# Sixteen result places, copied destinations, eight row places, and one DVE step of layer 0 moved

## The chip, the cores and the metric

One NeuronCore of a Trainium2 chip runs the whole program. The metric is the device time of one execution in microseconds. Engine names are those of the profile: PE is TensorE (PEld its weight loads), DVE is VectorE, ACT is ScalarE, POOL is GpSimd, SP is the engine whose queue issues most DMAs.

## The reference

The input x is 8 batches of 1024 nodes with 128 features, adj is 8 x 1024 x 1024. Four residual steps follow one another, in two layers of a graph part and an expert part:

```python
x = x + gnn0(layernorm(x), adj)     # h = n W + b; hp = leaky_relu(adj h); gate c; c n + (1-c) hp
x = x + ffn0(layernorm(x))          # top 2 of 8 experts, hidden 256, gelu, softmax weights of the two
x = x + gnn1(layernorm(x), adj)     # h = n W + b; hp = prelu(adj h)
x = x + ffn1(layernorm(x))          # top 2 of 8 experts, hidden 512, gelu
```

Each token goes through its two chosen experts only; the two results, weighted, are added to the token.

## The kernel before

Each layer has a graph stage over the 8 batches and an expert stage over 71 tiles of 256 rows (NTILES = 71). In the graph stage PE multiplies the adjacency block with h (L722), ACT copies the sums out, DVE forms hT (hT_evac, two halves per batch), PE turns hT back into rows (hp_rows, L735), DVE combines, normalises and routes. route_2 writes the destinations idx, rows writes the rows' copy and ids. POOL then sends the batch's 1024 x 2 rows to zq in DRAM, sorted by expert, with 16 indirect DMAs per batch (send, L1428); batch_ready waits for both rows and route_2.

In the expert stage SP loads tile i from zq into one of ZRING = 12 places (zr, L429). A place holds the row, its destination (column D) and its weight (column D + 1). PE transposes (turn), multiplies with W1 (up), ACT applies gelu, PE multiplies with W2 (down) and transposes back (turn_back). DVE scales the result by the weight into one of YRING = 8 places ye (y_evac, L1376). POOL scatters it to yq with two indirect DMAs per tile (give_back, L1439), which read the destination from the tile's place in zr. So a zr place is busy until POOL's scatter has landed (y_st), and SP waits for tile i - 12 to be back before it loads tile i. PE's loop in iteration i does turn(i+1), up(i), turn_back(i-3), down(i-2); DVE's does z_evac(i+1) in layer 0 or split(i-1) in layer 1, then y_evac(i-3), then some steps of other work (beside, ahead).

Four of the ye places lie in the last quarter of an adjacency buffer, four in dif. POOL executes in program order: in each layer first the 128 sends, then the 142 scatters. EARLY = 32 and CLEAR = 47: the first 32 tiles can be formed from batches 0 to 4, and tiles up to 46 hold all of their rows. At i = CLEAR + ZRING = 59 SP waits until tiles 0 to 46 are back and starts to load results: in layer 0 for layer 1's batches 0 and 1, in layer 1 for the final sums of batches 0 to 4 (load_last). Behind layer 0's tiles, graph(1) on SP loads the results of batch 2, waits for all tiles and then loads layer 1's second adjacency block, the rows and results of batch 3, and so on. At the very end SP waits for all tiles, loads the results of batches 5 to 7, DVE adds each batch's two results to its rows (L1417, L1419) and ACT's queue stores the outputs (L676).

In layer 0's graph loop DVE's order for a batch b is: route_1(b-1) with h_evac(b+1), then hT_evac(b, 1), then rows(b-1), and in the next iteration route_2(b-1), combine(b), gate(b).

## Time and profile before

| | |
|---|---|
| median of 3 runs | 875.86 us (874.41 to 876.17) |
| the profiled execution | 876.54 us, its span 874.4 us |
| busy: PE, DVE, ACT, POOL | 723.2, 626.1, 511.2, 562.4 us |
| instructions of POOL | 544 |
| DVE busy in each 20 us from 660 to 840 | 15.1 to 17.0 us |
| a row load of SP (L429, 130 KB), issue to landing | 3.1 us, median |
| mean granted TensorE clock | 0.929 of full speed |
| DMA | 175.61 MB, mean 201 GB/s |

The span runs from the first to the last instruction; 2.1 us lie around it. Busy time counts instructions in execution. For POOL it leaves out about 0.30 us between two indirect DMAs, in which it issues the next one, so a share of 64% is nearer to full than it looks.

### The profile page before, as it was taken

Reading aid. Unit: us, or ns where it says so; the run is one execution under the profiler, and the core shown is the slowest. Engines: PE = TensorE matmul, PEld = TensorE weight load, DVE = VectorE, ACT = ScalarE, POOL = GpSimd, SP = SyncE. Lnnn points to the kernel's source line nnn. Section 1 sums busy time; section 2 is a strip of 40 time slices with the busy share of each in tenths; the row PEclk is TensorE's granted clock in tenths of the full one; section 3 lists DMA queues with packets and bytes.
Section 4 is the critical chain, followed back from the end, with each engine's and each line's share of the span. In section 5 each row is a group of like instructions: output and inputs, shape, how many; then the busy total and the mean of one; then the engine's idle time right before and its main releaser. Section 6 shows DMA issues by size and latency. Waiting matters only on the chain.

```text
span 874.4 us, 16136 instructions
## 1 busy us (share of the span) xinstructions
PE 723.2 (83%) x4348; PEld 527.1 (60%) x4348; DVE 626.1 (72%) x2207; ACT 511.2 (58%) x1168; POOL 562.4 (64%) x544
## 2 busy tenths in 40 slices
PE   4899888892958899897899998973959999999950
PEld 3545444451746778786555544532858999999940
DVE  5477777688824446366578899888947888888875
ACT  2255555426736778677624445635747888888830
POOL 0007666667777777777504677777777877777870
PEclk9999999995879999999999999995989999999985
DMA  9549777624125577884397998752114454537627
GB/s 367 226 160 377 289 284 262 259 85 133 50 71 156 157 214 212 258 252 152 114 410 282 365 355 316 268 148 78 45 59 119 132 161 135 168 114 217 194 95 294
DMA packets 97669, 175.61 MB, mean 201 GB/s; under 512 B 14064, under 2 KB 60144, under 8 KB 97584
## 3 DMA queue, kind: packets, MB, share of 16 engines
q1 hardware_dynamic: 79152, 134.71, 46.3%
q0 software_dynamic: 17280, 35.69, 11.6%
q10 hardware_dynamic: 1152, 4.19, 1.2%
q8 instruction: 40, 0.66, 0.3%
q14 instruction: 45, 0.37, 0.1%
HBM read 122.30 MB, written 52.23 MB: 200 GB/s over the span
## 4 chain that ended last, share of the span: by engine, by line
PE 43%; POOL 23%; DVE 10%; issue 10%; DMA 7%; ACT 6%; SPq 0%; POOLq 0%; DVEq 0%; ACTq 0%
POOL zq L1428 15%; PE bank L722 11%; PE bank L841 9%; PE bank L860 9%; POOL yq L1439 8%; PE bank L706 3%; ACT dif L533 2%; ACT n L483 2%; PE bank L870 2%; DMA yq<-dif,zrb 2%; DMA zrb<-zq 2%; PE bank L838 2%; PE bank L691 2%; PE bank L822 2%; PE bank L855 1%
## 5 line engine op out<-in xcount | busy, mean ns | idle before, releaser
L1428 POOL DMA_INDIRECT zq<-zrow,idx x256 | 259.2, 1012 | 205.2 <-DVE idx L1136 126.8
L722 PE MATMUL bank<-adj,h 128*128 128x512 f32 x512 | 240.9, 611 | 1.1 <-DVE h L1069 1.1
L1439 POOL DMA_INDIRECT yq<-adj,zrb x144 | 152.6, 1060 | 43.9 <-issue 39.6
L1439 POOL DMA_INDIRECT yq<-dif,zrb x140 | 150.4, 1074 | 42.7 <-issue 40.2
L722 PEld LDWEIGHTS bank<-adj,h 128*128 128x128 f32 x512 | 94.7, 197 | 91.9 <-issue 90.3
L619 ACT ACTIVATE adj<-bank,b1tab 128x256 f32<-128x256 f32 x284 | 111.6, 475 | 5.9 <-PE bank L841 3.9
L841 PE MATMUL bank<-adj,wmem 128*128 128x256 f16 x852 | 108.4, 279 | 1.2 <-ACT adj L639 1.2
L860 PE MATMUL bank<-adj,wmem 128*128 128x256 f16 x852 | 105.7, 274 | 0.0
L627 ACT ACTIVATE adj<-bank,params 128x256 f32<-128x256 f32 x142 | 67.3, 474 | 56.3 <-PE bank L860 41.6
L1367 DVE TENSOR_TENSOR adj<-adj 128x512 f16<-128x512 f32 x142 | 91.4, 685 | 0.0
L619 ACT ACTIVATE adj<-bank,params 128x256 f32<-128x256 f32 x142 | 59.5, 470 | 51.8 <-PE bank L838 51.2
L860 PEld LDWEIGHTS bank<-adj,wmem 128*128 x852 | 83.8, 98 | 9.6
L841 PEld LDWEIGHTS bank<-adj,wmem 128*128 x852 | 82.2, 100 | 11.1 <-issue 1.5
L838 PE MATMUL bank<-adj 128*128 128x256 f32 x284 | 77.2, 396 | 6.9 <-DVE adj L1357 6.9
L1357 DVE TENSOR_SCALAR adj<-bank,params 128x256 f32<-128x256 f32 x71 | 38.5, 542 | 55.3 <-PE bank L817 55.3
L1376 DVE TENSOR_SCALAR adj<-bank,zrb 128x128 f32<-128x128 f32 x144 | 43.8, 346 | 46.4 <-PE bank L870 45.8
L855 PE MATMUL bank<-adj 128*128 128x256 f32 x284 | 73.6, 382 | 0.0
L1376 DVE TENSOR_SCALAR dif<-bank,zrb 128x128 f32<-128x128 f32 x140 | 42.6, 346 | 38.0 <-PE bank L870 37.5
L870 PE MATMUL bank<-params,adj 128*128 128x128 f32 x284 | 55.3, 277 | 5.0 <-ACT adj L627 2.6
L1364 DVE CAST adj<-adj 128x512 f16<-128x512 f32 x142 | 56.7, 430 | 2.3 <-ACT adj L619 2.2
L838 PEld LDWEIGHTS bank<-adj 128*128 128x128 f32 x284 | 50.5, 198 | 12.9 <-DVE adj L1357 8.6
L483 ACT ACTIVATE n<-xin,ln_m,ln_r 128x128 f32<-128x128 f32 x128 | 50.9, 482 | 9.7 <-DVE std L970 6.5
(213 smaller groups left out, 1076.4 us busy)
## 6 DMA issues: line engine op xcount, KB each, us to landing
adj<-in_adj_dram SPq DMA_DIRECT2D x60, 1024.0 KB, 10.3
zrb<-zq SPq DMA_DIRECT2D x142, 130.0 KB, 3.1
yin<-yq SPq DMA_DIRECT2D x18, 512.0 KB
xs<-x SPq DMA_DIRECT2D x16, 512.0 KB, 7.7
xin<-xs SPq DMA_DIRECT2D x12, 512.0 KB
adj<-yq SPq DMA_DIRECT2D x10, 512.0 KB, 5.0
xin<-in_x_dram SPq DMA_DIRECT2D x8, 512.0 KB, 8.1
zq<-zrow,idx POOLq DMA_INDIRECT x256, 3.6
```

Source lines behind the costliest of these rows:

```text
L483: ins = act.activation(dst[:, t, :], src[:, t, :], ACT.Identity, bias=ln_m[:, i, t:t + 1], scale=ln_r[:, i, t:t + 1])
L619: ins = act.activation(stage[l].h32[k if l else i % 4][:, 256 * c:256 * c + 256], hid_ps[k][c // 2][:, 256 * (c % 2):256 * (c % 2) + 256], ...
L722: ins = pe.matmul(acc[hf][:, :], h[j][:, t, 0:D], adjs[(b + l) % 2][:, t, 512 * hf:512 * hf + 512], start=(t == 0), stop=(t == T - 1))
L838: ins = pe.matmul(o, stage[0].w[i % WRING][:, c * P:c * P + P], zTe[k], start=True, stop=True)
L841: ins = pe.matmul(o, w1q[:, ds(e, 1), w, c * P:c * P + P], zTe[k][:, 256 * v:256 * v + 256], start=(n == 0), stop=(n == 2))
L855: ins = pe.matmul(yT_ps[:, 0:TILE], stage[0].w[i % WRING][:, HID[0] + c * P:HID[0] + c * P + P], stage[0].h32[i % 4][:, 256 * c:256 * c + ...
L860: ins = pe.matmul(yT_ps[:, 0:TILE], w2q[:, ds(e, 1), w, c * P:c * P + P], h16[i % 4][:, v, 256 * c:256 * c + 256], start=(c == 0 and n == ...
L870: ins = pe.transpose(y_ps[:, s * P:s * P + P], yT[i % 2][:, s * P:s * P + P], ident)
L1367: tt_(o[:, 1, 512 * hf:512 * hf + 512], src[:, 512 * hf:512 * hf + 512], o[:, 0, 512 * hf:512 * hf + 512], ALU.subtract).then_inc(y.h16, 1)
L1376: ins = V.tensor_scalar(buf.ye[i % YRING][:, s, :], y_ps[:, s * P:s * P + P], zr[i % ZRING][:, s, D + 1:D + 2], None, ALU.mult)
L1428: pool.indirect_dma_start(out=zq[l], out_offset=bass.IndirectOffsetOnAxis(ap=idx[b % 2][:, t, k:k + 1], axis=0), in_=zrow[b % 2][:, t, k, ...
L1439: pool.indirect_dma_start(out=yq[l], out_offset=bass.IndirectOffsetOnAxis(ap=zr[i % ZRING][:, s, D:D + 1].bitcast(u32), axis=0), in_=stage ...
```

## The change

YRING becomes 16 and ZRING 8. DVE copies each tile's destinations out of zr into dest, a ring of its own with 16 places, just ahead of y_evac's two operations; POOL's scatters take them from there, and y_st has 16 semaphores, one per result place. A zr place is thus free once DVE is done with the tile, and SP waits for y_done of tile i - 8. The 16 result places lie in dif, a new buffer yeb, and in x3 (layer 0), or adjacency memory and n1T (layer 1). For the places in x3, y_evac waits at tiles 7 and 11 of layer 0 until x3 has been stored, and layer 1's first two combines wait until the last scatters out of x3 are back. The waits for results that stood at CLEAR + ZRING stay at i = 59 (LASTS_AT). In layer 0, from batch 2 on, rows(b-1) now comes ahead of hT_evac(b, 1). The scratch zTe and yT of layer 0 move within their buffer.

```diff
--- before.py
+++ after.py
@@ -47,10 +47,11 @@
 EARLY = EARLY_B * NODES * TOPK // TILE - E
 CLEAR = EARLY + (EARLY_B * NODES * TOPK - EARLY * TILE + E * (TILE - 1)) // TILE
 LATE = NTILES - EARLY
+LASTS_AT = CLEAR + 12
 NEXT_HI, NEXT_B1, NEXT_X, NEXT_LN = 39, 51, 59, 66
 XRING, BESIDE = 4, (3, 5)
 WRING = 4
-ZRING, YRING = 12, 8
+ZRING, YRING = 8, 16
 assert EARLY % 8 == 0 and EARLY <= EARLY_B * NODES * TOPK // TILE - (E - 1)
 
 
@@ -126,6 +127,8 @@
         base, tid = sb("base", [P, E]), sb("tid", [P, T * TOPK])
         early = sb("early", [P, 3, E])
         zrb = sb("zrb", [P, ZRING, HALVES, ROW])
+        dest = sb("dest", [P, YRING, HALVES], u32)
+        yeb = sb("yeb", [P, 1024])
 
         xin = [sb(f"xin{i}", [P, T, D]) for i in range(XRING)]
         yin = sb("yin", [P, T, TOPK, D])
@@ -179,13 +182,15 @@
                            [piece(512 * i, 512 * i + 512) for i in range(4)]
                 self.h16 = [piece(2048 + 1024 * i, 3072 + 1024 * i).bitcast(f16).rearrange("p (k n) -> p k n", k=2)
                             for i in range(4)]
-                self.ye = [a.rearrange("p (s f) -> p s f", s=HALVES) for a in
-                           [piece(6144 + 256 * i, 6400 + 256 * i) for i in range(4)]
-                           + [alias(dif, 256 * i, 256 * i + 256) for i in range(4)]]
-                self.zTe = [piece(7168 + 256 * i, 7424 + 256 * i) for i in range(2)]
+                quarters = lambda a: [a[:, 256 * i:256 * i + 256].rearrange("p (s f) -> p s f", s=HALVES) for i in range(4)]
+                in_x3 = [alias(a, 0, 1024) for a in x3] if l == 0 else [piece(6144, 7168), n1T[:, :]]
+                in_dif = quarters(alias(dif, 0, 1024))
+                self.ye = in_dif[:3] + quarters(yeb[:, :]) + quarters(in_x3[0]) + quarters(in_x3[1]) + in_dif[3:]
+                at = 7168 if l else 4096
+                self.zTe = [piece(at + 256 * i, at + 256 * i + 256) for i in range(2)]
                 if l == 1:
                     self.zTe = [a.bitcast(f16) for a in self.zTe]
-                self.yT = [piece(7680 + 256 * i, 7936 + 256 * i) for i in range(2)]
+                self.yT = [piece(at + 512 + 256 * i, at + 768 + 256 * i) for i in range(2)]
                 self.w = [piece(2048 + 2 * HID[0] * i, 2048 + 2 * HID[0] * (i + 1)) for i in range(WRING)]
 
         stage = [Stage(0), Stage(1)]
@@ -248,21 +253,21 @@
 
         LY = [Layer(0), Layer(1)]
 
-        zr_in, y_st = [sem(f"zr_in{i}") for i in range(ZRING)], [sem(f"y_st{i}") for i in range(ZRING)]
+        zr_in, y_st = [sem(f"zr_in{i}") for i in range(ZRING)], [sem(f"y_st{i}") for i in range(YRING)]
         f_x, f_y = sem("f_x"), [sem(f"f_y{i}") for i in range(len(ylast))]
         f_sum, f_out = sem("f_sum"), sem("f_out")
 
-        def uses(l, i):
-
-            return l * len(range(i % ZRING, NTILES, ZRING)) + i // ZRING + 1
+        def uses(l, i, ring):
+
+            return l * len(range(i % ring, NTILES, ring)) + i // ring + 1
 
         def back(l, i):
 
-            return 32 * uses(l, i)
+            return 32 * uses(l, i, YRING)
 
         def arrived(l, i):
 
-            return 16 * uses(l, i)
+            return 16 * uses(l, i, ZRING)
 
         def sent(b):
 
@@ -368,8 +373,8 @@
                     sp.wait_ge(s, 16 * (NB // 2))
 
             def tiles_back(l, n):
-                for i in range(n - ZRING, n):
-                    sp.wait_ge(y_st[i % ZRING], back(l, i))
+                for i in range(n - YRING, n):
+                    sp.wait_ge(y_st[i % YRING], back(l, i))
 
             def load_last(b, part):
                 k, t = b % len(ylast), part * T // 2
@@ -420,12 +425,12 @@
                         sp.wait_ge(y.pads, 16 * PADS)
                         for j in range(2):
                             sp.wait_ge(y.scat[j], sent(NB - 2 + j))
-                    if i == CLEAR + ZRING:
+                    if i == LASTS_AT:
                         tiles_back(l, CLEAR)
                     if i % 8 == 0:
                         row = numbers(start, i, ZROWS - TILE, mybir.EngineType.SP)
                     if i >= ZRING:
-                        sp.wait_ge(y_st[i % ZRING], back(l, i - ZRING))
+                        sp.wait_ge(y.y_done, i - ZRING + 1)
                     sp.dma_start(zr[i % ZRING], zq[l][ds(row[i % 8], TILE), :].rearrange("(s p) f -> p s f", p=P))\
                         .then_inc(zr_in[i % ZRING], 16)
                     k = i - PADS_AT
@@ -446,8 +451,8 @@
                             x3_all_stored(0)
                         if 0 <= k < 2 * XRING - 2 and k % 2 == 1:
                             load_rows(1, k // 2)
-                        if i in (CLEAR + ZRING, CLEAR + ZRING + 1):
-                            load_results(0, i - CLEAR - ZRING)
+                        if i in (LASTS_AT, LASTS_AT + 1):
+                            load_results(0, i - LASTS_AT)
                         if i in (NEXT_X + 6, NEXT_X + 7):
                             load_results(1, i - NEXT_X - 6)
                     else:
@@ -457,7 +462,7 @@
                         if 0 <= k < 3 * NB and k % 3 == 0:
                             b = k // 3
                             sp.dma_start(xlast[b], xs_v[1][b * P:(b + 1) * P, :, :]).then_inc(f_x, 16)
-                        k = i - CLEAR - ZRING
+                        k = i - LASTS_AT
                         if 0 <= k < 2 * EARLY_B:
                             load_last(*divmod(k, 2))
 
@@ -1147,6 +1152,9 @@
                         cmb.begin(b)
                         if b >= 2:
                             dve.wait_ge(y.x3_stored[j], 16 * (b // 2))
+                        elif l == 1:
+                            for i in range(7 + 4 * b, 11 + 4 * b):
+                                dve.wait_ge(y_st[i], back(0, NTILES - YRING + (i - NTILES) % YRING))
                         dve.wait_ge(y.h_done, 3 * b + 3)
                         dve.wait_ge(y.nrm, NRM_ALL[l] * (b + 1))
                         if l == 1:
@@ -1253,8 +1261,11 @@
                     write(norms(y, b + 2 if first else None, b - 1, nrm[l]))
                     write(route_1(b - 1), *([h_evac(b + 1)] if b < NB - 1 else []),
                           *([first_tables(l)] if b - 2 == EARLY_B - 1 else []))
+                    if l == 0:
+                        write(rows(b - 1))
                     hT_evac(b, 1)
-                    write(rows(b - 1))
+                    if l == 1:
+                        write(rows(b - 1))
                 last = NB - 1
                 write(route_2(last - 1))
                 combine(last, (0, 1, 2))
@@ -1371,7 +1382,10 @@
 
                     dve.wait_ge(y.y_ps, i + 1)
                     if i >= YRING:
-                        dve.wait_ge(y_st[(i - YRING) % ZRING], back(l, i - YRING))
+                        dve.wait_ge(y_st[i % YRING], back(l, i - YRING))
+                    if l == 0 and i in (7, 11):
+                        dve.wait_ge(y.x3_stored[i // 11], 16 * (NB // 2))
+                    V.tensor_copy(dest[:, i % YRING, :], zr[i % ZRING][:, :, D].bitcast(u32))
                     for s in range(HALVES):
                         ins = V.tensor_scalar(buf.ye[i % YRING][:, s, :], y_ps[:, s * P:s * P + P],
                                               zr[i % ZRING][:, s, D + 1:D + 2], None, ALU.mult)
@@ -1438,8 +1452,8 @@
                     for s in range(HALVES):
                         pool.indirect_dma_start(
                             out=yq[l],
-                            out_offset=bass.IndirectOffsetOnAxis(ap=zr[i % ZRING][:, s, D:D + 1].bitcast(u32), axis=0),
-                            in_=stage[l].ye[i % YRING][:, s, :], in_offset=None).then_inc(y_st[i % ZRING], 16)
+                            out_offset=bass.IndirectOffsetOnAxis(ap=dest[:, i % YRING, s:s + 1], axis=0),
+                            in_=stage[l].ye[i % YRING][:, s, :], in_offset=None).then_inc(y_st[i % YRING], 16)
 
                 for b in range(NB):
                     batch_ready(b)
```

## Rows read from the trace of the kernel before

**Rows 1.** The page, part 4: shares of the chain that ended last, by engine.
```profile
PE 43%; POOL 23%; DVE 10%; issue 10%; DMA 7%; ACT 6%; SPq 0%; POOLq 0%; DVEq 0%; ACTq 0%
```

**Rows 2.** List of waits, POOL: who waited for whom, us in total, times, longest.
```profile
POOL zq L1428 <- DVE idx L1136: 126.8, 9, 64.9
```

**Rows 3.** Timeline, POOL: start us, us, engine, line, what, count, [idle before <-releaser].
```profile
186.97 0.96 POOL L1428 DMA_INDIRECT zq<-zrow,idx  x1 [4.78 <-DVE idx L1136]
...
469.51 0.95 POOL L1428 DMA_INDIRECT zq<-zrow,idx  x1 [39.35 <-DVE idx L1136]
...
493.26 0.95 POOL L1428 DMA_INDIRECT zq<-zrow,idx  x1 [2.54 <-DVE idx L1136]
...
646.19 0.95 POOL L1439 DMA_INDIRECT yq<-adj,zrb  x1 [0.30 <-issue]
...
853.42 0.96 POOL L1439 DMA_INDIRECT yq<-dif,zrb  x1 [0.30 <-issue]
```

**Rows 4.** Windows, POOL alone: length, busy (instructions), clock, DMA share, GB/s.
```profile
248.00:430.00 182.00, 138.53 (x143) 0.96 0.61 179
...
656.00:838.00 182.00, 144.61 (x122) 0.99 0.52 151
```

**Rows 5.** Timeline, PE, layer 1: the first matmuls of three successive tiles.
```profile
652.01 0.61 PE L822 MATMUL bank<-ident,zrb 128*128 128x128 f16 x4 [8.86 <-DMA zrb<-zq]
...
657.93 0.39 PE L822 MATMUL bank<-ident,zrb 128*128 128x128 f16 x4
...
660.99 0.39 PE L822 MATMUL bank<-ident,zrb 128*128 128x128 f16 x4
```

**Rows 6.** Timeline, SP: two row loads of layer 1, issued when tiles 46 and 47 returned.
```profile
786.06 3.13 SPq L429 DMA_DIRECT2D zrb<-zq  x2
```

**Rows 7.** Timelines, SP and DVE, at the start of layer 1.
```profile
431.50 2.15 SPq L347 DMA_DIRECT2D adj<-in_adj_dram  x4
...
449.31 2.49 DVE L1036 TENSOR_TENSOR xin<-xin,yin 128x1024 f32<-128x1024 f32 x2 [2.07 <-DMA yin<-yq]
```

**Rows 8.** Timelines, DVE and PE, around hT of one batch of layer 0.
```profile
133.91 0.69 DVE L1078 SCALAR_TENSOR_TENSOR hT<-hpc 128x512 f32<-128x512 f32 x1
134.51 0.69 DVE L1197 COPY zrow<-zrow 128x1024 f32<-128x1024 f32 x1
...
136.72 0.34 DVE L1136 TENSOR_REDUCE idx<-pp 128x8 uint32<-128x64 f32 x2
136.98 0.28 DVE L1159 TENSOR_TENSOR gl<-h,bank 128x3 f32<-128x3 f32 x3
...
134.65 1.43 PE L735 MATMUL bank<-idw,hT 128*128 128x137 f32 x10 [0.21 <-DVE hT L1078]
```

**Rows 9.** The end: timeline of all engines, then one stretch of the windows view.
```profile
845.02 1.21 DVE L1417 TENSOR_TENSOR xin<-xin,adj 128x1024 f32<-128x1024 f32 x1
...
855.82 1.81 SPq L378 DMA_DIRECT2D zrow<-yq  x4
...
857.11 7.66 ACTq L676 DMA_DIRECT2D out_dram<-n  x2
...
868.87 1.23 DVE L1417 TENSOR_TENSOR z<-z,adj 128x1024 f32<-128x1024 f32 x1 [0.40 <-DMA adj<-yq]
...
864.00:866.00 2.00, 0.00 (x0) 0.00 (x0) 0.41 (x2) 0.00 (x0) 0.00 (x0) 0.50 1.04 426
```

**Rows 10.** Timelines, POOL and DVE; then line L1125: count, ns min/median/max, starts, form.
```profile
121.52 1.45 POOL L1428 DMA_INDIRECT zq<-zrow,idx  x1 [0.30 <-issue]
123.28 0.96 POOL L1428 DMA_INDIRECT zq<-zrow,idx  x1 [0.30 <-issue]
...
121.45 0.69 DVE L1078 SCALAR_TENSOR_TENSOR hT<-hpc 128x512 f32<-128x512 f32 x1 [1.47 <-ACT hpc L542]
...
123.37 0.17 DVE L955 TENSOR_SCALAR ln_r<-ln_r 128x16 int32<-128x16 int32 x1
...
L1125 DVE COPY zrow<-rt_w x16: 174/175/396, 63.2 to 606.5; 128x8 f32<-128x8 f32 x16
```

## Prediction

> **What bounds the kernel now.** I read the views in this order: the chain of work that ended last, the list of waits of POOL, POOL's timeline, and then the timelines of the other engines around each place where POOL starts to run without a gap. The chain [rows 1] suggests TensorE first (43%) and POOL second (23%). It follows one path through work that runs side by side, so I asked which engine never stands still. POOL waited for DVE only nine times in all, 126.8 us together [rows 2], and the last two of these waits are the 39.35 us and the 2.54 us ahead of 469.51 and 493.26 [rows 3]. From 186.97 to 430.16 and from 493.26 to 854.38 it issues indirect DMAs back to back: layer 0's last sends and all of its 142 result scatters, then layer 1's sends and its 142 scatters. TensorE's stall in layer 1 (8.86 us idle at 652.01, then a slow clock: 5.92 us to the next tile where 3.06 is the rule [rows 5]) waits for rows, the rows for a free place, the place for POOL's first scatter at 646.19 [rows 3]. It is long and visible, but behind it POOL is still the later one: DVE finishes its last tile just before 845.02 [rows 9], POOL its last scatter at 854.38 [rows 3].
>
> So there are five pieces: POOL's run in layer 0, the passage between the layers, POOL's sends, POOL's scatters in layer 1, and the tail of 20 us behind the last scatter. The change can help only where it moves POOL's starts, POOL's pace or the tail.
>
> **The change, part by part.**
>
> (a) *Sixteen places for results.* Before, DVE could be 8 tiles ahead of POOL, and SP's row loads 12. Now DVE may be 16 ahead. In layer 0 POOL's scatters fill the stretch to 430.16: 182 us hold 143 indirect DMAs, 138.5 us busy, the rest the 0.30 between two [rows 4]. They take 1.27 us each, two a tile, and never wait for a result. More places in front of a queue that is never empty end nothing earlier: 0 for this run. The same in layer 1 for the 8.86 us: TensorE goes on through them, the next tile starts 11.9 us earlier (646.1 in place of 657.93), and these 11.9 us turn into a longer queue before POOL.
>
> (b) *Eight places for rows, freed by DVE.* The load of tile i now waits for DVE's result i-8, which comes three iterations after its rows are used, so some four iterations of 3.06 us (12 us) are left for a load that takes 3.1 us at the median (the page). Hidden. If the cover fails, TensorE stops a few us, and that again falls into POOL's queue. One limit stays: at i = 59 SP waits until tiles up to 46 are back. In layer 0 the lead is therefore 12 and not 16 at tile 59, and TensorE stands there while POOL works through several tiles of 2 x 1.27 us, up to 20 us (an estimate). POOL has about eight results waiting then, 20 us of work, so nothing is lost; without them its run would be cut and each us of gap would be a us of the time. In layer 1 SP's load that waits for tile 46 goes out at 786.06 [rows 6]; TensorE would want tile 59 at 657.93 + 46 x 3.06 - 11.9 = 786.7. I add 1.8 to the return (see d) and 3.1 for the load: 791.0, so a stop of 4.3 us, and some 2.5 more for a slow clock behind it (a little less than 5.92 - 3.06 [rows 5]). Of the 11.9 us about 5 remain.
>
> (c) *The copies.* 142 copies of two words per partition on DVE. The nearest row is a copy of eight: 175 ns at the median, 396 at most [rows 10]. In layer 1 DVE is idle for about 0.5 us of each 3.06 (about 16.5 busy in most stretches of 20, see the table), in layer 0 for more: hidden, 0 on DVE. If the cover failed, a tile would be 0.1 us later, still ahead of POOL. Their effect on POOL is the open cost. A 0.69 us operation of DVE that starts at 121.45 lengthens POOL's DMA to 1.45 from 0.96, but the next DMA, at 123.28, lies wholly beside a series of operations of 0.17 us, like the one at 123.37, and takes 0.96 [rows 10]. So small operations cost POOL nothing there. Bounds: from 0 to the copy's full 0.17 for each, 24 us. I take 0, by the row that is nearest in size.
>
> The Trainium skill's page "SBUF — State Buffer" (section "SBUF: two separate sides") says that an fp32 copy within SBUF takes a port pair that GpSimd needs to write descriptors, exclusively, and that GpSimd then stands until the operation ends and about 115 ns longer. By that each copy that meets a descriptor write would cost POOL up to the copy and 0.115 us, an estimate of 40 us for 142 of them; the DMA at 121.52 agrees with the mechanism, the one at 123.28 speaks against the price for short operations.
>
> (d) *POOL's pace in layer 1.* Beside DVE's busy tiles a scatter takes 182/122 = 1.49 us, against 1.27 in layer 0 [rows 4]. Before, the first eight, from 646.19, ran while DVE stood still behind TensorE's stall; now DVE works: 8 x 0.22 = +1.8. Against this, the stop at tile 59 and DVE's end some 5 us earlier leave 12 us in which about eight scatters run undisturbed: -1.8. Sum 0, bounds -3 to +3: 142 scatters at 0.02 us more or less, a tenth of the difference between the two layers.
>
> (e) *The passage.* Layer 0's tiles end some us earlier (about 8 by my count, and nothing hangs on it), since tiles 59 to 70 are no longer paced by POOL. But SP holds layer 1's second adjacency block until all tiles are back; it goes out at 431.50, and behind it in the queue are the rows and results of batch 3, for which DVE waits 2.07 us at 449.31 [rows 7]. From there DVE runs without a pause to the routing that starts POOL at 469.51. The bytes ahead in the queue are the same, so the earlier start of batch 0 gains little: bounds -2.07 and 0, I take -0.5, near the end for which the unchanged queue speaks, as SP can issue this load some 2 us earlier.
>
> (f) *hT behind the rows, layer 0.* DVE's order was hT at 133.91, rows from 134.51, destinations at 136.72, gate at 136.98 [rows 8]. All run in a row, hT did not wait for ACT, so the sum on DVE is unchanged and the destinations come at the same time. hT comes later by the rows (0.69 and two of some 0.17, overlapping: 0.9 us); TensorE's ten matmuls behind it (134.65, 1.43 long) then end at 136.98, just when DVE's gate reads them. Price 0 if this holds, up to 0.9 for each of the four batches through which POOL's start at 186.97 hangs: 0 to +3.6. I take 0. Past 186.97 POOL has work without a break, so batches 6 and 7 don't set it.
>
> (g) *The tail.* The last three batches' results are loaded after POOL's last scatter: six loads of 512 KB from 855.82; the last sum starts at 868.87 [rows 9]. The outputs of batches 3 and 4 go out in the same stretch, the fifth at 857.11, as DVE's final sums start only at 845.02. DVE is now free about 5 us earlier, so the fifth store goes out near 852, ahead of the loads. That frees 0.5 to 1 MB, at the 426 GB/s of the row at 864 [rows 9] 1.2 to 2.5 us, and a little more as the engines move less per us while both directions mix. Bounds 0 and -3.5, I take -2.5.
>
> **Sum.** 0 (layer 0) + 0 (hT) - 0.5 (passage) + 0 (pace) + 0 (copies) - 2.5 (tail) = -3.0. The profiled execution took 876.5, so 873.5 in its terms; it was 0.7 above the median of the three runs, 875.9, so I forecast 872.9.
>
> **The rivals.** *One: the copies hold POOL (slower).* If each of the 142 copies meets a descriptor write with a price of 0.07 us or more on average (half of them at about their length), POOL's two runs grow by 10 us, and nothing covers it: 883. It decides from 3/142 = 0.02 us a copy. For it: POOL is the bound and does lengthen beside DVE. Against: the DMA at 123.28. Chance 0.13. *Two: the stall's time reaches the end.* If POOL's 1.49 us were in truth waiting for results, not its own pace, it could catch up at 1.27 and the 11.9 us less the stop at tile 59 would come through: with the tail some 7 us, 866. Against: between two scatters there is 0.30 us and no wait for a result in the whole run. Chance 0.08. *Three: the gain of the tail is lost,* because the stop at tile 59 is longer (a load queued behind others, a slow clock) and DVE ends at 845 again, or because hT's delay lands on the gate and eats it: 875 to 877. Chance 0.23. *Four: the change does not do what it says:* the wait at tile 59 keeps the lead at 12 in the whole last part. This is so, and is counted above.
>
> **How the numbers follow.** The forecast (872.9, its own range 870.5 to 874) has 0.48; the passage or POOL's pace falling well (868.5 to 870.5) has 0.08; rivals one to three have 0.13, 0.08 and 0.23. A measurement of this kernel can tell about 0.2% (1.75 us) from no change. Faster than 874.1: 0.48 + 0.08 + 0.08 = 0.64. Within: 0.23. Slower than 877.6: 0.13. The range takes in the forecast, the lucky pace and rival three and leaves out rival two and most of rival one: 868.5 to 877.5.
>
> **What would show it.** TensorE without a pause near 643 to 652, but one of 3 to 5 us near 786 to 791 and a long one near tile 59 of layer 0. POOL's start at 186.97 unmoved, its first send of layer 1 between 467.4 and 469.5, its last scatter within 2 us of 854.4, no wait in its scatters. DVE's final sums from about 840, the fifth output store before 853, the last sum near 866. Wrong would be: scatters of layer 0 above 1.27 us (rival one), scatters of layer 1 near 1.3 (rival two), DVE waiting for TensorE ahead of the gate in layer 0 (the hT price).

## The result, and the profile after

The changed kernel takes 870.38 us (median of 20 executions, 866.65 to 872.40), the kernel before, beside it, 875.46. The ratio is 0.994, with a 95% interval of 0.9926 to 0.9954: faster, by some 5 us. The forecast was 872.9. The direction is the predicted one and the time lies in the range. But the parts do not add up the predicted way: most of the gain comes from the part that I had priced at nothing, or as a loss, and a loss that I had not priced hides a part of it. That the total fits is in part luck.

The profiled execution after has a span of 864.4 us against 874.4 before. It is the fastest of the 20, so its 10 us are more than the 5 to explain, and some pieces below vary by up to 3 us between profiles of one kernel. Waits of POOL, then POOL's timeline at the same places as [rows 3]:

```profile
POOL zq L1442 <- DVE idx L1141: 117.0, 8, 61.5
```

```profile
177.22 0.96 POOL L1442 DMA_INDIRECT zq<-zrow,idx  x1 [3.14 <-DVE idx L1141]
...
459.46 0.95 POOL L1442 DMA_INDIRECT zq<-zrow,idx  x1 [39.09 <-DVE idx L1141]
...
484.63 0.96 POOL L1442 DMA_INDIRECT zq<-zrow,idx  x1 [4.33 <-DVE idx L1141]
...
634.74 1.18 POOL L1453 DMA_INDIRECT yq<-dif,dest  x1 [0.31 <-DVE adj L1390]
...
845.77 0.95 POOL L1453 DMA_INDIRECT yq<-yeb,dest  x1 [0.30 <-issue]
```

The rule of the prediction holds: POOL still has two runs without a break, and the time follows their starts, their pace and the tail. Against [rows 2, 3] POOL's run of layer 0 starts 9.75 us earlier (177.22, not 186.97), where I had written "unmoved". The first send of layer 1 is 10.05 earlier, the first scatter of layer 1 11.45, the last scatter only 7.65. From the last scatter's start to the end of the span it is 18.63 us, against 20.98 (874.4 - 853.42). As a sum, from the start of each piece to that of the next:

| piece | before | after | change |
|---|---|---|---|
| first send of all, layer 0 | 65.35 | 61.99 | -3.36 |
| from there to the run of layer 0 (five batches) | 121.62 | 115.23 | -6.39 |
| that run, to its last scatter | 241.94 | 242.20 | +0.26 |
| passage to layer 1's first send | 40.60 | 40.04 | -0.56 |
| to the start of the second batch's sends | 23.75 | 25.17 | +1.42 |
| sends, to the first scatter | 152.93 | 150.11 | -2.82 |
| scatters of layer 1 | 207.23 | 211.03 | +3.80 |
| tail | 20.98 | 18.63 | -2.35 |

The -2.82 in the sends is no effect of the change: the kernel before with the copies alone has 150.09 us there, with the order alone 150.15 (both are described below).

The large entry is in layer 0's batches. Two of them start 23.9 us apart before (90.07, 113.95, 137.85, 161.75) and 22.3 after (86.71, 108.99, 131.30, 153.58). TensorE's timeline in one of these batches (start, length, engine, line, what, count, idle before), first of the kernel before, then after:

```profile
137.63 4.45 PE L722 MATMUL bank<-adj,h 128*128 128x512 f32 x10
144.81 0.66 PE L691 MATMUL bank<-params,n 128*128 128x128 f32 x4 [2.72 <-ACT n L483]
145.30 3.04 PE L722 MATMUL bank<-adj,h 128*128 128x512 f32 x4
148.13 1.06 PE L691 MATMUL bank<-params,n 128*128 128x128 f32 x4
```

```profile
129.00 1.43 PE L740 MATMUL bank<-idw,hT 128*128 128x137 f32 x10 [1.23 <-DVE hT L1083]
130.27 6.17 PE L727 MATMUL bank<-adj,h 128*128 128x512 f32 x14
138.26 0.66 PE L696 MATMUL bank<-params,n 128*128 128x128 f32 x4 [1.82 <-ACT n L488]
138.76 1.88 PE L727 MATMUL bank<-adj,h 128*128 128x512 f32 x4
140.48 0.60 PE L696 MATMUL bank<-params,n 128*128 128x128 f32 x4
```

Before, TensorE finishes its aggregate (adj times h) early, stands once for 2.72 us until ACT has the next normalised rows, and the four matmuls behind that take 3.04 us. After, it first stands 1.23 us for the late hT (0.21 before [rows 8]), so it reaches the same wait later and stands 1.82 there, and the same four matmuls take 1.88. With the group behind them (1.06 and 0.60) that is 1.62 us, the 1.6 by which the batches differ. The windows view says what differs. Each row has the busy time of PE, PEld, DVE, ACT and POOL, then TensorE's granted clock as a share of 2.4 GHz, DMA share and GB/s; before, then after:

```profile
90.00:115.00 25.00, 22.03 (x85) 11.96 (x84) 18.68 (x98) 12.62 (x32) 16.75 (x17) 0.93 0.76 285
115.00:140.00 25.00, 22.02 (x85) 12.10 (x84) 18.68 (x95) 13.18 (x34) 16.70 (x17) 0.93 0.72 269
```

```profile
90.00:115.00 25.00, 21.07 (x86) 11.28 (x84) 20.27 (x101) 14.87 (x38) 18.29 (x19) 1.00 0.82 305
115.00:140.00 25.00, 20.96 (x88) 11.80 (x89) 18.85 (x94) 14.15 (x35) 18.31 (x18) 1.00 0.80 294
```

TensorE has the same work in both, but before it spends a part of each batch at the lower of its two clocks, 1.2 GHz (0.93 of 2.4 as a mean), and the batch's chain runs through it.

**My theory, and its rivals.** Theory: splitting TensorE's idle time keeps its clock up, and that is the gain; rings and copies are worth about nothing. Rival A: the rings carry the gain. Rival B: the new order shortens DVE's chain itself, and the clock is only a witness. The experiments follow in this order: the parts alone, the clock, then what still differed in layer 1 and in the tail. Every ratio is against the kernel before on the same chip.

### The profile page after: what moved, and what is told of

The parts are those of the page before. It is cut to its first block, busy times and chain, and to the rows that moved or that the text cites. A ratio compares the mean times of both kernels' runs of the same rounds, so it can differ in the third digit from the quotient of the medians.

```text
span 864.4 us, 16276 instructions
## 1 busy us (share of the span) xinstructions
PE 709.7 (82%) x4348; PEld 523.1 (61%) x4348; DVE 634.0 (73%) x2349; ACT 511.5 (59%) x1168; POOL 564.2 (65%) x544
## 4 chain that ended last, share of the span: by engine, by line
PE 51%; DVE 22%; ACT 9%; DMA 6%; POOL 5%; issue 5%; SPq 1%; ACTq 0%; POOLq 0%; DVEq 0%
PE bank L727 10%; PE bank L846 9%; PE bank L865 8%; PE bank L843 6%; PE bank L860 6%; POOL yq L1453 5%; PE bank L875 3%; ACT n L488 3%; DMA yin<-yq 2%; ACT dif L538 2%; PE bank L711 2%; DVE xin L1041 2%; ACT z L488 2%; PE bank L822 2%; DVE st L1043 1%
## 5 line engine op out<-in xcount | busy, mean ns | idle before, releaser
L727 PE MATMUL bank<-adj,h 128*128 128x512 f32 x512 | 235.2, 599 | 1.1 <-DVE h L1074 1.1
L846 PE MATMUL bank<-adj,wmem 128*128 128x256 f16 x852 | 107.1, 277 | 1.2 <-ACT adj L644 1.2
L865 PE MATMUL bank<-adj,wmem 128*128 128x256 f16 x852 | 104.5, 272 | 0.0
L1453 POOL DMA_INDIRECT yq<-yeb,dest x80 | 87.5, 1093 | 24.4 <-issue 24.1
L1453 POOL DMA_INDIRECT yq<-dif,dest x76 | 79.8, 1050 | 23.2 <-issue 20.7
L1388 DVE COPY dest<-zrb 128x2 uint32<-128x2 uint32 x142 | 32.5, 229 | 73.9 <-PE bank L875 72.6
L1453 POOL DMA_INDIRECT yq<-x,dest x64 | 61.6, 962 | 19.5 <-issue 18.3
L740 PE MATMUL bank<-idw,hT 128*128 128x137 f32 (+1 forms) x256 | 40.0, 303 | 19.6 <-DVE hT L1083 11.3
```

Source lines behind the costliest of these rows:

```text
L727: ins = pe.matmul(acc[hf][:, :], h[j][:, t, 0:D], adjs[(b + l) % 2][:, t, 512 * hf:512 * hf + 512], start=(t == 0), stop=(t == T - 1))
L846: ins = pe.matmul(o, w1q[:, ds(e, 1), w, c * P:c * P + P], zTe[k][:, 256 * v:256 * v + 256], start=(n == 0), stop=(n == 2))
L865: ins = pe.matmul(yT_ps[:, 0:TILE], w2q[:, ds(e, 1), w, c * P:c * P + P], h16[i % 4][:, v, 256 * c:256 * c + 256], start=(c == 0 and n == ...
L1453: pool.indirect_dma_start(out=yq[l], out_offset=bass.IndirectOffsetOnAxis(ap=dest[:, i % YRING, s:s + 1], axis=0), in_=stage[l].ye[i % YRI ...
```

## The parts alone

**Rings and copies without the order.** In the changed kernel:

```
-                    if l == 0:
-                        write(rows(b - 1))
                     hT_evac(b, 1)
-                    if l == 1:
-                        write(rows(b - 1))
+                    write(rows(b - 1))
```

> The changed kernel with layer 0's order of before (hT's second half ahead of the rows); rings and copies stay changed. If the order carries most of the gain by way of TensorE's clock in layer 0's batches, POOL's unbroken sends of layer 0 start near 187 us again, a batch of layer 0 takes 23.9 us, and only the tail's gain is left: 872.0 to 873.5 us. If the rings carry it, the time stays near 870.4 and the start of the unbroken sends near 177.

Measured: 875.88 us, ratio 1.0002 (0.9973 to 1.0030), above the 872.0 to 873.5 that I expected. Batches are 23.7 to 23.9 us apart and the run of layer 0 starts at 185.16. Rival A falls. The tail alone did shrink (19.3 us from the last scatter's start), as forecast, but the total did not follow; where that went is taken up in the section on the tail.

**The order alone**, in the kernel before: the same five lines the other way round.

> The kernel before with the rows ahead of hT's second half in layer 0 alone; rings of 12 and 8 and no copies. If the order is what speeds the batches, a batch of layer 0 takes 22.3 us, POOL's unbroken sends start at 177 to 182, the stretches of 90 to 165 us show a granted clock of 1.00, and the time is 869.5 to 872.5. If the batches' pace came with the new buffers' places, it stays at 23.9 and the time within 0.2% of 875.5.

Measured: 867.61 us in six executions, ratio 0.9915 (0.9884 to 0.9946), even below the 869.5 to 872.5 that I expected. Batches 22.3 us apart, clock 1.00 from 90 to 165, POOL's run of layer 0 from 180.03. One edit of two statements gives the whole gain.

**The copies alone**, in the kernel before:

```
+                    V.tensor_copy(dest[:, i % YRING, :], zr[i % ZRING][:, :, D].bitcast(u32))
...
-                            out_offset=bass.IndirectOffsetOnAxis(ap=zr[i % ZRING][:, s, D:D + 1].bitcast(u32), axis=0),
+                            out_offset=bass.IndirectOffsetOnAxis(ap=dest[:, i % YRING, s:s + 1], axis=0),
```

The cut leaves out the declaration of dest and a wait in layer 1's first eight tiles, until their places in dest are free.

> The kernel before plus one copy of the destinations for each tile on VectorE, and POOL reads the copy; rings of 12 and 8 and the order of before. If the copies hold nothing up: within 0.2% of 875.5, layer 0's scatters stay 0.96 us and layer 1's 1.15 to 1.18. If the two engines' shared side of the memory is felt, every one of the 142 copies costs POOL up to 0.3 us more: layer 0's scatters near 1.00, and the time up to 880.

Measured: 875.71 us, ratio 0.9999 (0.9976 to 1.0023). Layer 0's scatters have a mean of 0.974 us (0.970 before), layer 1's 1.177 (1.164). The 142 copies hold POOL by nothing that shows in layer 0. In layer 1 the difference is 0.014 us a scatter, 2.0 us for 142, but by one profile each: the four others with the old rings and layer 1's old order lie between 1.149 and 1.164. So a small price in layer 1 is not shown and not excluded.

**Order alone and the changed kernel side by side.** The first six executions of the order alone looked better than the changed kernel, so both were run again on one chip.

> The changed kernel itself, beside the order alone on one chip. If rings and copies cost nothing on top of the order, the two agree within 0.2%. If they cost in layer 1 (its scatters went at 1.497 us each against 1.455 with the order alone), this one is 2 to 4 us behind it: near 870.5 against 867.5.

> The kernel before with the rows first in layer 0 alone, again, with more executions, for the comparison with the changed kernel: 867 to 868 if its first six executions were typical; 870 to 871 if rings and copies cost nothing and those six were luck.

Measured: 868.63 us (0.9928; 0.9903 to 0.9952) for the changed kernel, 869.38 (0.9955; 0.9931 to 0.9979) for the order alone, between the two times that I had set against each other for it. The intervals overlap: on top of the order, rings and copies neither give nor cost what can be measured.

The two profiles of the order alone bear on the table's first line. The first send is at 64.83 in one and at 62.09 in the other, with the same code. In both, TensorE stood 3.36 or 3.37 us ahead of the same ten matmuls; first profile, then second:

```profile
40.55 2.65 PE L735 MATMUL bank<-idw,hT 128*128 128x137 f32 x10 [3.36 <-DVE hT L1078]
```

```profile
40.41 1.43 PE L735 MATMUL bank<-idw,hT 128*128 128x137 f32 x10 [3.37 <-DVE hT L1078]
```

The same wait was followed once by the lower clock and once not. The moved steps come only behind the first send, so I take most of the -3.36 us for chance between executions. It is not fully shown: the four profiles with layer 0's old order all have their first send at 63.9 or later (63.94 to 65.78), and of the ten with the new order six have it at 62.0 to 62.3. Nor does this line explain why the profile gained 10 us and the median 5: the second profile of the changed kernel has its first send at 62.11 too and a span of 867.0, and of the two profiles of the order alone the one with the late first send is the shorter (864.4 against 867.0).

## Is it the clock or the order?

**Filling the wait, order untouched.** In the kernel before, ahead of a batch's first transposes (t1):

```
+                        if l == 0 and b >= 1:
+                            pe.wait_ge(y.t1_done, 2 * (b + 1))
+                            for _ in range(12):
+                                pe.transpose(trb[0][:, 0:P], ident, ident)
                         t1(l, b + 1, 0)
```

> The kernel before, order and rings untouched, with twelve 128x128 transposes of no use on TensorE in the 2.7 us in which it waits for a batch's first normalised rows (layer 0, batches 1 to 6). If the idle stretch of 2.7 us is what lowers the clock, and the clock is what makes a batch 23.9 us long, the batch takes 22.3 to 22.8 us, the granted clock of 90 to 165 us is 1.00, POOL's unbroken sends start at 177 to 181, and the time is 868 to 872. If it is the order of VectorE's work that shortens the batch, the batch stays at 23.9 and the time within 0.2% of 875.5, or above it by what the transposes add.

Measured: 871.76 us, ratio 0.9963 (0.9934 to 0.9991). TensorE's timeline and a window:

```profile
139.13 1.48 PE L789 MATMUL bank<-params 128*128 128x128 f32 x12
142.01 0.66 PE L691 MATMUL bank<-params,n 128*128 128x128 f32 x4 [1.40 <-ACT n L483]
142.50 1.88 PE L722 MATMUL bank<-adj,h 128*128 128x512 f32 x4
```

```profile
115.00:140.00 25.00, 23.16 (x106) 13.70 (x105) 20.25 (x99) 14.89 (x38) 17.80 (x19) 1.00 0.80 296
```

This is the experiment that decides. TensorE has more work than before, DVE's order is the old one, and yet the batches are 22.3 us apart (90.48, 112.79, 135.05, 157.32) and the run of layer 0 starts at 180.95. Rival B falls for the batches: with DVE's order as before, a full clock is enough for all of the 1.6 us. The total gained less than with the order (0.9963 against 0.9915 and 0.9955, intervals that overlap). In this profile 3 us went in the passage (43.1 us against 40.1), but so they did in the second profile of the order alone (43.1), so this is not the filler's doing.

**The same filling in the changed kernel** (six transposes, for its shorter wait):

> The changed kernel with six 128x128 transposes of no use on TensorE in the 1.8 us in which it waits for the normalised rows (layer 0, batches 1 to 6). The granted clock there is 1.00 already, so by the theory of the clock a batch stays at 22.3 us and the time is within 0.2% of 870.4. If the shorter idle time has a worth of its own beyond the clock, the batch takes under 22 us and the time is 866 to 869.

Measured: 868.51 us, 0.9928 (0.9901 to 0.9955), the ratio of the changed kernel beside it. Batches 22.3 us apart. In these batches, where the clock is already up, a shorter wait is worth nothing.

**Rows first in layer 1 too** (the kernel before, both layers).

> The kernel before with the rows first in both layers. In layer 1 TensorE waits only 0.2 to 2.0 us at a time for hT and none of it at a lower clock past batch 1; so the theory of the clock expects nothing beyond the order in layer 0 alone (867 to 870), and perhaps 1 us off the 2.54 us that POOL waits ahead of its second batch. If rows first helps by itself, POOL's first sends of layer 1 start 1 to 2 us sooner and the time is 865 to 867. If hT's second half is then late for TensorE, idle stretches of over 1 us come into layer 1's batches, and the time is 868 to 872.

Measured: 878.60 us, ratio 1.0044 (1.0019 to 1.0070): slower than before, 9 us behind the order in layer 0 alone, which ran beside it (869.38), and outside every range that I had given. Layer 1 has no gate after the rows, and its waits are split differently. With the order of before TensorE stood 0.74 us for hT and 1.11 for h in a batch (first fence); with rows first it stands once for 2.44 us, and some of these waits are followed by the lower clock (second):

```profile
526.28 1.43 PE L735 MATMUL bank<-idw,hT 128*128 128x136 f32 x10 [0.74 <-DVE hT L1081]
542.25 0.70 PE L706 MATMUL bank<-wtx,n1T 128*128 128x136 f32 x4 [1.11 <-DVE h L1069]
547.45 1.43 PE L735 MATMUL bank<-idw,hT 128*128 128x136 f32 x10 [0.74 <-DVE hT L1081]
```

```profile
508.07 1.91 PE L735 MATMUL bank<-idw,hT 128*128 128x136 f32 x10 [2.44 <-DVE hT L1081]
531.24 1.43 PE L735 MATMUL bank<-idw,hT 128*128 128x136 f32 x10 [2.45 <-DVE hT L1081]
552.72 2.17 PE L735 MATMUL bank<-idw,hT 128*128 128x136 f32 x10 [2.44 <-DVE hT L1081]
```

POOL waits for batches that it never waited for with the old order, and the first scatter comes at 649.71 in place of 639.33. The same edit is a gain in one layer and a loss in the other.

**Is that loss the clock's as well?** The same kernel with transposes in layer 1's wait:

```
                     if b >= 2:
+                        if l == 1:
+                            for _ in range(12):
+                                pe.transpose(hpb[1][:, 0:P], ident, ident)
                         hp_rows(l, b - 1, (1, 2))
```

> The kernel with the rows first in both layers, and twelve 128x128 transposes of no use on TensorE in layer 1, where it waits 2.44 us a batch for hT's second half. If the clock that falls behind these waits is what made rows first in layer 1 cost 9 us, the granted clock of 490 to 570 us is 1.00 throughout, layer 1's first scatter comes at 640 to 645 us in place of 649.7, and the time is 869 to 873. If hT's delay costs by itself (2.44 us in each of six batches, whatever the clock), the first scatter stays at 647 to 650 and the time at 876 to 879.

Measured: 876.20 us, ratio 1.0002 (0.9975 to 1.0029). The profile does what the clock theory asks (clock 1.00 in all stretches from 490 to 570, first scatter at 643.58, span 870.4), but the median lies by the other theory, and the executions run from 871.07 to 879.81. The ratio came down from 1.0044 to 1.0002, which is some 3.7 of the 9 us, and the two intervals overlap. The first scatter's time flatters the clock, as layer 1 began early in this profile. Counted from layer 1's first send, the first scatter comes after 174.6 us with the old order in layer 1 (the order alone, run beside it), 184.6 with rows first and 180.7 with the transposes: they bring back 3.9 of 9.9 us. So the clock is likely some 4 us of the loss, and the larger part is something else. hT's delay by itself is what I take it for: even at full clock a batch here takes 21.5 us against 21.2, and POOL still waits once where it did not with the old order (1.52 us at 574.50). With one profile each these shares are estimates, and what makes the larger one is not shown.

## Layer 1's pace

The table has +3.8 us in layer 1's scatters, and with 16 places it is always there. From the first to the last scatter of layer 1 it takes 211.0, 211.3, 209.2 and 210.3 us in the four profiles with both rings changed (after, again, rings alone, filled), and 207.2, 208.2, 205.1, 206.7 and 205.8 in those with the old ones and the old order in layer 1; the 208.2 is the copies alone. The first 14 scatters show where it begins: 18.8 us before, 21.2 after. Before, they lay beside TensorE's stall [rows 5], in which DVE had nothing to do; after, TensorE runs through (no idle stretch from 621 to 664), and so does DVE. POOL's scatters beside it take 1.23 us, not 0.96. Of the 142, 112 take over 1.1 us after and 99 before. Two kernels ask which of DVE's operations does that.

```
-                        tt_(o[:, 1, 512 * hf:512 * hf + 512], src[:, 512 * hf:512 * hf + 512],
-                            o[:, 0, 512 * hf:512 * hf + 512], ALU.subtract).then_inc(y.h16, 1)
+                        tt_(o[:, 1, 512 * hf:512 * hf + 64], src[:, 512 * hf:512 * hf + 64],
+                            o[:, 0, 512 * hf:512 * hf + 64], ALU.subtract).then_inc(y.h16, 1)
```

> The changed kernel with layer 1's low halves subtracted over 64 of each 512 columns (the rest of the low halves is not computed, so layer 1's numbers are not the reference's). It asks what stretches layer 1's scatters on POOL from 0.96 to 1.19 us beside VectorE: if the subtractions (0.64 us each), the scatters fall to 0.96 to 1.02 us, POOL catches up with TensorE, and the time falls by 8 to 25 us. If the casts (0.38 us each), they stay at 1.15 to 1.2 and the time is within 2 us of 870. If it is traffic of transfers, neither this nor the next moves them.

and, in its place, the casts:

```
-                        V.tensor_copy(o[:, 0, 512 * hf:512 * hf + 512], src[:, 512 * hf:512 * hf + 512]).then_inc(y.hhi, 1)
+                        V.tensor_copy(o[:, 0, 512 * hf:512 * hf + 64], src[:, 512 * hf:512 * hf + 64]).then_inc(y.hhi, 1)
```

> The changed kernel with layer 1's high halves cast over 64 of each 512 columns (the rest is not computed, so layer 1's numbers are not the reference's); the subtractions stay whole. If the casts stretch layer 1's scatters, these fall to 0.96 to 1.02 us and the time falls by 8 to 25 us; if the subtractions do, the scatters stay at 1.15 to 1.2 us.

Measured: 856.58 us (0.9794; 0.9747 to 0.9841) and 855.93 us (0.9793; 0.9747 to 0.9839), four executions each. I had expected one of the two to be the cause; both are. POOL in layer 1: the changed kernel, then short subtractions, then short casts:

```profile
681.81 1.24 POOL L1453 DMA_INDIRECT yq<-dif,dest  x1 [0.30 <-issue]
683.35 1.22 POOL L1453 DMA_INDIRECT yq<-dif,dest  x1 [0.30 <-issue]
684.88 1.23 POOL L1453 DMA_INDIRECT yq<-dif,dest  x1 [0.30 <-issue]
```

```profile
682.03 0.96 POOL L1453 DMA_INDIRECT yq<-dif,dest  x1 [0.30 <-issue]
683.29 0.95 POOL L1453 DMA_INDIRECT yq<-dif,dest  x1 [0.31 <-issue]
684.55 0.96 POOL L1453 DMA_INDIRECT yq<-dif,dest  x1 [0.30 <-issue]
```

```profile
681.92 0.95 POOL L1453 DMA_INDIRECT yq<-dif,dest  x1 [0.30 <-issue]
683.18 1.25 POOL L1453 DMA_INDIRECT yq<-dif,dest  x1 [0.30 <-issue]
684.73 0.96 POOL L1453 DMA_INDIRECT yq<-dif,dest  x1 [0.30 <-issue]
```

Casts and subtractions follow each other on DVE without a gap, some 2.0 us of 3.06, and with both whole most scatters meet one of them; with either short, most slip between: 30 and 32 of the 142 take over 1.1 us, not 112, up to 1.23 us beside the whole casts and up to 1.50 beside the whole subtractions. Layer 1's scatters then take 192.4 and 192.7 us in all, not 211. The tail takes a part back (25.3 and 24.0 us from the last scatter's start, not 18.6), and the time falls by 12 to 15 us. So the removed stall did not turn into a longer queue for free: it took away undisturbed time of POOL. The first 14 scatters show 2.4 of the 3.8 us, the last 20 give 0.6 back, and 2.0 lie in between; what makes these is not shown, and the copies may have a share in them. The Trainium skill's page "SBUF — State Buffer" (section "SBUF: two separate sides") has a vector operation in a two-port mode hold, for its whole length, a port pair that GpSimd also needs, and one with two SBUF inputs hold it against a GpSimd operation that reads SBUF. The 1.23 us beside the casts and up to 1.50 beside the subtractions agree. The copies of two words, 0.17 us each, show no price: in layer 0 of the changed kernel 55 scatters ran beside one, and all of them took 0.95 to 0.97 us.

## The tail

> The changed kernel with the final sums held back until the results of tile 66 have landed, so that they start some 9 us ahead of POOL's last scatter, as before the change, in place of 18 us. If their early start is what shortens the tail (20.0 to 18.1 us from the last scatter's end), the tail is 19.5 to 20.5 us again and the time 1.5 to 2.5 us over the changed kernel's 868.6 to 870.4. If the tail is set by the last loads alone, it stays at 17.7 to 18.3 us and the time is the same.

The edit, ahead of the final sums of the changed kernel:

```
+            dve.wait_ge(y_st[66 % YRING], back(1, 66))
             dve.wait_ge(f_x, 16 * NB)
```

Measured: 869.09 us, ratio 0.9959 (0.9934 to 0.9983), against the changed kernel's 0.9928 (0.9903 to 0.9952) and 0.9940 (0.9926 to 0.9954), all measured apart. The first sum, in the changed kernel and here, and then the changed kernel's fifth store, loads and last sum, which answer to [rows 9]:

```profile
828.78 1.22 DVE L1431 TENSOR_TENSOR xin<-xin,adj 128x1024 f32<-128x1024 f32 x1
```

```profile
835.69 1.23 DVE L1432 TENSOR_TENSOR xin<-xin,adj 128x1024 f32<-128x1024 f32 x1 [5.55 <-DMA yq<-dif,dest]
```

```profile
840.88 0.34 ACTq L681 DMA_DIRECT2D out_dram<-n  x1
...
848.07 1.77 SPq L383 DMA_DIRECT2D zrow<-yq  x4
...
858.87 1.23 DVE L1431 TENSOR_TENSOR z<-z,adj 128x1024 f32<-128x1024 f32 x1
```

From the last scatter's start to the end it is 20.0 us here (865.4 - 845.37), 19.1 from its end, in neither of the two ranges that I had set. The four kernels that have both rings and early sums have 18.63, 19.08, 19.3 and 19.1; those with the old rings have 20.98, 20.06, 22.22, 20.94 and 20.4 (20.72 and 23.86 with rows first in both layers). So perhaps 1 us of the tail's 2.35 answers to the sums' start, by one profile. The ratios are 1.7 and 2.7 us apart and their intervals overlap, so the total does not show it either.

That leaves one line of the table, the +1.42 us to the start of layer 1's second batch of sends. It is the clock again, this time as a loss. TensorE in layer 1's first batches, in the kernel before and then in the changed one:

```profile
463.22 0.63 PE L706 MATMUL bank<-wtx,n1T 128*128 128x136 f32 x4
465.04 0.96 PE L735 MATMUL bank<-idw,hT 128*128 128x136 f32 x6 [1.19 <-DVE hT L1081]
466.08 2.82 PE L722 MATMUL bank<-adj,h 128*128 128x512 f32 x6
```

```profile
453.10 0.70 PE L711 MATMUL bank<-wtx,n1T 128*128 128x136 f32 x4 [1.32 <-DVE h L1074]
454.99 1.71 PE L740 MATMUL bank<-idw,hT 128*128 128x136 f32 x6 [1.20 <-DVE hT L1086]
456.89 3.59 PE L727 MATMUL bank<-adj,h 128*128 128x512 f32 x6
```

The wait for hT is the same, but after the change another of 1.32 us lies just ahead of it, and the next twelve matmuls take 5.3 us, not 3.8. The four profiles with both rings have this and need 25.2 to 25.6 us to the second batch; the five with the old ones have not, and need 23.75. In the late sums, which have both rings, the first wait did not come, and it is 23.75.

That closes the account of the rings. The mean of the four profiles with both rings and early sums, against that of the five with the old ones: +3.8 us in layer 1's scatters, +1.6 to the second batch, -1.9 in the tail, -1.6 in the passage, -1.2 in layer 1's sends, -0.4 in layer 0's run. The sum is +0.3, in keeping with the 1.0002 of the rings alone. Only the first three stand clear of chance: the passage is 40.0 to 40.1 us in the four and 40.1 to 43.1 in the five, but one and the same kernel, the order alone, has both 40.1 and 43.1.

## Why the prediction was right, and where it failed

**(a) Sixteen places: 0.** Right for layer 0: its run kept its length (241.94 and 242.20), and rings alone changed nothing. In layer 1 TensorE's stall went, as said, but at the price under (d).

**(b) Eight row places.** Right. TensorE stops at tile 59, in layer 0 for up to 18.6 us (first fence, the list of waits of TensorE) without a gap in POOL's run, in layer 1 for 2.27 and 1.12 us (second) where I had 4.3, and with no slow clock behind (1.00 from 775 to 795).

```profile
PE bank L822 <- DMA zrb<-zq: 19.9, 2, 18.6
```

```profile
781.19 0.40 PE L827 MATMUL bank<-ident,zrb 128*128 128x128 f16 x4 [2.27 <-DMA zrb<-zq]
...
785.54 0.40 PE L827 MATMUL bank<-ident,zrb 128*128 128x128 f16 x4 [1.12 <-DMA zrb<-zq]
```

**(c) Copies: 0.** Right by the copies alone (0.9999), whose interval leaves room for 2 us. The small operations beside POOL [rows 10] were the proper row to price them by; rival one (883) did not come.

**(d) Pace of layer 1: 0, bounds -3 to +3.** Mis-sized. The sign of its first term was right and its reason too (undisturbed time lost with the stall, +1.8); it measured +2.4 over the first 14 scatters. The second (-1.8 for an undisturbed end) came to -0.6 over the last 20, as DVE's final sums moved up beside the last scatters, and two of these took 1.97 us where before it was one. For the +2.0 in between there was no term. Together +3.8, outside the bounds. The large price behind it was in [rows 4], 1.49 against 1.27 us, and I took it as given.

**(e) Passage: -0.5.** -0.56 in the profile; but profiles of one kernel differ by 3 us here, so this is no proof. Behind it the sum had no term at all for the start of the second batch, which came 1.4 us later.

**(f) hT behind the rows: 0, bounds 0 to +3.6. This is the step that failed.** I wrote that the sum on DVE is unchanged "and the destinations come at the same time", and allowed no gain. All that was true inside one batch: ahead of POOL's run the gate waited nowhere longer than before. What I left out is what a later hT does to TensorE: the earlier wait grows from 0.21 to 1.23 us and the later one shrinks from 2.72 to 1.82, the clock stays at 2.4 GHz, and four of the five batches are 1.6 us shorter. By the table it is -6.4 us over the batches ahead of 186.97 [rows 3]. It could have been asked of the profile before: 2.72 us idle, four matmuls of 3.04 us behind it, a clock of 0.93 in each stretch of 90 to 165, all in layer 0's batches, through which POOL's start hangs. I had used the slow clock behind a wait in layer 1 [rows 5], and did not look for it where I moved TensorE's input.

**(g) Tail: -2.5, bounds 0 to -3.5.** -2.35 in the profile, about -1.9 as a mean of profiles. The sums start at 828.78, not 840, the fifth store at 840.88, the last sum at 858.87. But 10 of the sums' 16 us are layer 1's earlier start: from layer 1's first send to the first sum it is 369.3 us, against 375.5, so 6 us sooner, close to the 5 that I had. How much of the tail hangs on it is not shown; one profile says about half.

**The rivals.** Rival two's mechanism (POOL waits for results) did not occur; its 866 is near the fastest executions for another reason. Rival four's limit, the lead of 12 at tile 59, is there and costs nothing that shows. Rival three's loss of the tail's gain did come, but by POOL's pace and not by the stop at tile 59 or by hT's delay on the gate, and the order more than made up for it. So the median, 2.5 us below the forecast, is the sum of a missed gain of about 6 and missed losses of about 4. That they largely cancel, and so leave the time near the forecast, is luck. Three of the signs that I had named did not come: POOL's start at 186.97 moved, layer 1's first send came 8 us ahead of its range, and the last scatter 6 us ahead of its own.

## What to carry to other kernels

Before you price a reordering on one engine at "the same sum", list for every engine it feeds where its idle stretches will lie afterwards, and read the granted clock behind each of them. In layer 0 two short waits of TensorE, with 7.4 us of work between them, were worth 1.6 us a batch more than one long one. The same edit in the other layer made one long wait of two and cost 9 us, some 4 of them by the clock. And two short waits with 0.7 us of work between them were followed by the lower clock as well, so it is the row behind the wait that tells. Where an indirect DMA engine is the bound, a stall elsewhere can be its only undisturbed time, so removing it is not free; look first for the vector operations beside it, which here were worth 12 to 15 us, more than the whole change, though in kernels that leave out a part of the numbers. No version with the full computation beats the changed kernel or the order alone by what can be measured; the order alone does it with two statements.

## What the runs showed of the hardware that I had not expected

- One idle stretch of TensorE of 2.72 us was followed by matmuls at a lower clock (3.04 us for four where 1.88 is the rule), batch after batch; stretches of 1.23 and 1.82 us in one batch were not, nor was one of 1.40 us behind twelve transposes. But 1.32 and 1.20 us with 0.7 us of work between them were (six matmuls of 1.71 us where 0.96 is the rule). Identical waits can go either way: 3.36 and 3.37 us once to 2.65 us for ten matmuls and once to 1.43, and in layer 1 the 2.44 us waits to 1.91, 1.43 and 2.17.
- Matmuls of no use in a wait can make a kernel faster (0.9963), by keeping the clock at 1.00.
- DVE's casts to f16 (two of 0.38 us a tile) lengthen an indirect DMA issued on POOL beside them from 0.96 to up to 1.23 us, its subtractions (two of 0.64) to up to 1.50; a copy of two words (0.17 us) does not, in 55 of 55 cases of layer 0.
